# Splitting the second layer's first operands inside the first layer's last body but one

## The diff under test

In body 11 of 13 of layer 0 (`ROUNDING`) ScalarE now rounds the first two batches' inputs of layer 1 and the weight columns of `q0`, `k0` and `v0`; VectorE and GpSimd subtract. The rounded values go to new tensors `zu` and `first_hi`, which lie where layer 0's `wqkv`, `wao`, `wq`, `wkv` and `cT` lay. The load of the first context rows is issued earlier. Layer 1 has 10 parts left, splits two of them ahead of its first step, and takes `q0`, `k0` and `v0` from `first_hi`. `vpg` of the third stage moves to where `wih0` lies.

```diff
+        with ExitStack() as c:
+            zu = [c.enter_context(nc.sbuf_tensor(f"zu{p}", [P, 2, 2, 2, P], F32R)) for p in ("h", "l")]
+            first_hi = c.enter_context(nc.sbuf_tensor("first_hi", [P, 4, 4, P], F32R))
...
+        ROUNDING = BODIES - 2
+        def early(w):
+            return (w[:, 0:2 * NQ].rearrange("p (t c) -> p t c", t=2)[:, :, 0:P],
+                    w[:, 2 * NQ:2 * NQ + D].rearrange("p (t c) -> p t c", t=2))
...
 # GpSimd
+            def early_rests():
+                for n in (2, 3):
+                    for k, (low, raw) in enumerate(zip(early(lows[n]), early(raws[n]))):
+                        pool.wait_ge(early_hi, 4 * k + n + 1)
+                        pool.tensor_tensor(low, raw, first_hi[:, n, 2 * k:2 * k + 2, :].bitcast(F32), ALU.subtract)
...
                 units(add_mask, 7)
+                if g == ROUNDING:
+                    early_rests()
...
 # ScalarE
+            def early_rounding():
+                act.wait_ge(l1_weights_in, 64)
+                act.wait_ge(first_u_in, 16)
+                for k in range(2):
+                    for n, raw in enumerate(raws):
+                        nc.scalar.copy(first_hi[:, n, 2 * k:2 * k + 2, :], early(raw)[k]).then_inc(early_hi, 1)
+                    nc.scalar.copy(zu[0][:, k, :, :, :], early_inputs(k)).then_inc(early_zu_hi, 1)
...
                 pairs(read, -1, "k")
+                if g == ROUNDING:
+                    early_rounding()
                 pairs(read, -4, "T2")
...
 # VectorE
+            def early_rests():
+                for k in range(2):
+                    for n in range(2):
+                        dve.wait_ge(early_hi, 4 * k + n + 1)
+                        nc.vector.tensor_tensor(early(lows[n])[k], early(raws[n])[k],
+                                                first_hi[:, n, 2 * k:2 * k + 2, :].bitcast(F32), ALU.subtract)
+                    dve.wait_ge(early_zu_hi, k + 1)
+                    nc.vector.tensor_tensor(zu[1][:, k, :, :, :], early_inputs(k), zu[0][:, k, :, :, :].bitcast(F32),
+                                            ALU.subtract)
...
                 units(invert, -4)
+                if g == ROUNDING:
+                    early_rests()
...
 # layer 1
-        PARTS = ["qk0", "v0", "qk1", "qk2", "v1", "qk3", "qk4", "v2", "qk5", "qk6", "v3", "qk7"]
-        AT_ONCE = 4
+        PARTS = ["qk1", "qk2", "v1", "qk3", "qk4", "v2", "qk5", "qk6", "v3", "qk7"]
+        AT_ONCE = 2
...
 # layer 1, ScalarE, ahead of the first step
-            round_z(0)
             round_part(0)
-            round_u(0)
+            for name in AHEAD[:2]:
+                round_work(0, name)
             for n in range(1, AT_ONCE):
                 round_part(n)
-            for name in AHEAD[:2]:
-                round_work(0, name)
...
 # layer 1, VectorE, ahead of the first step
-            rest_z(0)
             rest_part(0)
-            rest_u(0)
+            for name in AHEAD[:2]:
+                rest_work(0, name)
             for n in range(1, AT_ONCE):
                 rest_part(n)
-            for name in AHEAD:
+            for name in AHEAD[2:]:
                 rest_work(0, name)
```

More of the change, by code:

```diff
@@ L104, in program @@
         first_u_in = ctx.enter_context(nc.semaphore("first_u_in"))
-        raw_place = ExitStack()
-        wz0_raw, wz1_raw, wi0_raw, wi1_raw = (raw_place.enter_context(nc.sbuf_tensor(n, [P, 3 * NQ], F32)) for n in (
-            "wz0_raw", "wz1_raw", "wi0_raw", "wi1_raw"))
+        with ExitStack() as c:
+            wz0_raw, wz1_raw, wi0_raw, wi1_raw = (sb(n, [P, 3 * NQ], c) for n in (
+                "wz0_raw", "wz1_raw", "wi0_raw", "wi1_raw"))
+        wzl0, wzl1, wil0, wil1 = (ctx.enter_context(nc.sbuf_tensor(n, [P, 3 * NQ], F32R)) for n in (
+            "wzl0", "wzl1", "wil0", "wil1"))
+        with ExitStack() as c:
+            zu = [c.enter_context(nc.sbuf_tensor(f"zu{p}", [P, 2, 2, 2, P], F32R)) for p in ("h", "l")]
+            first_hi = c.enter_context(nc.sbuf_tensor("first_hi", [P, 4, 4, P], F32R))
         l1_weights_in = ctx.enter_context(nc.semaphore("l1_weights_in"))
@@ L117, in program @@
             layer0(nc, locals())
-        raw_place.close()
-        wzl0, wzl1, wil0, wil1 = (ctx.enter_context(nc.sbuf_tensor(n, [P, 3 * NQ], F32R)) for n in (
-            "wzl0", "wzl1", "wil0", "wil1"))
+        sb("rounded_early", [P, 32 * P])
         if "B" in phases:
@@ L135, in layer0 @@
         "psum", "xs", "ident", "mean_w", "cols", "half_neg", "col"))
-    (l1_weights_in, wz0_raw, wz1_raw, wi0_raw, wi1_raw) = (v[n] for n in (
-        "l1_weights_in", "wz0_raw", "wz1_raw", "wi0_raw", "wi1_raw"))
+    (l1_weights_in, first_u_in, ub, zu, first_hi) = (v[n] for n in (
+        "l1_weights_in", "first_u_in", "ub", "zu", "first_hi"))
+    raws, lows = ([v[n + e] for n in ("wz", "wi") for e in ends] for ends in (("0_raw", "1_raw"), ("l0", "l1")))
     NB = 2
@@ L164, in event @@
             return e
-        rows = sb("rows", [P, ROWS["bvpg"]])
         wqkv = sb("wqkv", [P, 2, 3 * D])
@@ L170, in layer0 @@
         wkv = sb("wkv", [P, 2, 2 * D])
+        cT = sb("cT", [P, 2, TOK])
+        rows = sb("rows", [P, ROWS["bvpg"]])
         wco = sb("wco", [P, 2, D])
@@ L179, in layer0 @@
         lnT = [sb(f"lnT{k}", [P, 2, TOK]) for k in range(3)]
-        cT = sb("cT", [P, 2, TOK])
         qT = [sb(n, [P, 2, 2, TOK]) for n in ("qT", "cqT")]
@@ L283, in layer0 @@
             sem(f"weights_in_{n}") for n in ("cols", "rows", "qkv", "ao", "kv", "q", "co", "1", "2", "mask"))
+        early_hi, early_zu_hi = sem("early_hi"), sem("early_zu_hi")
         consts_made = sem("consts_made")
@@ L343, in wait_of, with early_inputs @@
                 eng.wait_ge(*w)
+        ROUNDING = BODIES - 2
+        def early(w):
+            return (w[:, 0:2 * NQ].rearrange("p (t c) -> p t c", t=2)[:, :, 0:P],
+                    w[:, 2 * NQ:2 * NQ + D].rearrange("p (t c) -> p t c", t=2))
+        def early_inputs(s):
+            return (ub[:, :, :] if s else xs[:, 0:NB, :]).rearrange("p b (c l) -> p c b l", c=2)
         block = ctx.enter_context(nc.Block())
@@ L396, in _ @@
             load_weights((wco, "wco_in", w_co), (w1, "w1_in", w_1), (w2, "w2_in", w_2))
-            for w, src, c in ((wz0_raw, "wz_in", 0), (wz1_raw, "wz_in", 1), (wi0_raw, "wi_in", 0),
-                              (wi1_raw, "wi_in", 1)):
-                sp.dma_start(w[:, :], v[src][c * P:(c + 1) * P, :]).then_inc(l1_weights_in, 16)
+            for n, w in enumerate(raws):
+                sp.dma_start(w[:, :], v["wi_in" if n >= 2 else "wz_in"][n % 2 * P:(n % 2 + 1) * P, :])\
+                    .then_inc(l1_weights_in, 16)
+            sp.dma_start(ub[:, :, :], v["ctx_in"].rearrange("b p d -> p b d")[:, 0:2, :]).then_inc(first_u_in, 16)
             for g in range(3, R0 + 2):
@@ L405, in _ @@
             sp.wait_ge(w_mask, 16)
[L406 to L409, removed]
         @block.gpsimd
@@ L1092 @@
 LATE_3 = ((("l2_prob", 2, 2, BANK), ("l2_pT", 2, BANK)),
-          (("x2", 2, 2, D), ("x2b", 2, 2, D), ("fin", 2, 2, D)))
+          (("x2", 2, 2, D), ("x2b", 2, 2, D), ("fin", 2, 2, D)),
+          (("vpg", 2, 2, 2, D),), ())
 def third_stage(nc, v, ctx, late, joins):
@@ L1103, in third_stage @@
     HALVES = B // 2
-    prob, pT, x2, x2b, fin = (late[n] for n in ("l2_prob", "l2_pT", "x2", "x2b", "fin"))
+    prob, pT, x2, x2b, fin, vpg = (late[n] for n in ("l2_prob", "l2_pT", "x2", "x2b", "fin", "vpg"))
     def sb(name, shape):
@@ L1121, in third_stage @@
     qk = sb("l2_qk", [P, 2, D])
-    vpg = sb("vpg", [P, 2, 2, 2, D])
     gT = sb("gT", [P, CI])
@@ L1494, in layers123 @@
         "sb", "psum", "xs", "ident", "mean_w", "half_neg", "col"))
-    (wz0_raw, wz1_raw, wi0_raw, wi1_raw, wzl0, wzl1, wil0, wil1) = (v[n] for n in (
-        "wz0_raw", "wz1_raw", "wi0_raw", "wi1_raw", "wzl0", "wzl1", "wil0", "wil1"))
+    (wz0_raw, wz1_raw, wi0_raw, wi1_raw, wzl0, wzl1, wil0, wil1, zu, first_hi) = (v[n] for n in (
+        "wz0_raw", "wz1_raw", "wi0_raw", "wi1_raw", "wzl0", "wzl1", "wil0", "wil1", "zu", "first_hi"))
     NB = 2
@@ L1535, in layers123 @@
         wz = [[high(f"wzh{c}", LATE_3[c]) for c in range(2)], [wzl0, wzl1]]
-        wi = [[sb(f"wih{c}", [P, 3 * NQ], F32R) for c in range(2)], [wil0, wil1]]
+        wi = [[high(f"wih{c}", LATE_3[2 + c]) for c in range(2)], [wil0, wil1]]
         wo = [sb("woh", [P, PAIRS, P], F32R), wol]
-        zu = [sb(f"zu{p}", [P, 2, 2, NB, P], F32R) for p in ("h", "l")]
         q = [sb(f"q{p}", [P, 2, 2, NB, P], F32R) for p in ("h", "l")]
@@ L1545, in layers123 @@
         aT = [sb(f"aT{p}", [P, 2, NB, D], F32R) for p in ("h", "l")]
-        ub, first_u_in = v["ub"], v["first_u_in"]
+        ub = v["ub"]
         y, ysq = (sb(f"l1_{n}", [P, NB, D]) for n in ("y", "ysq"))
@@ L1575, in rounded, with columns @@
             n = "v" + name[1] if name[0] == "v" else "qk" + name[1]
-            return 2 * (PARTS.index(n) + 1)
```

(26 more changed lines are left out.)

## The computation

```python
def layer0(x, ctx):                       # 16 heads of 16
    x = x + attention(split(layernorm(x) @ w_qkv), ltor_mask) @ w_ao
    x = x + attention(layernorm(x) @ w_q, ctx @ w_kv, cross_mask) @ w_co
    return x + gelu(layernorm(x) @ w1 + b1) @ w2 + b2

def layer1(z, u):                         # u is the context
    for i, (s, e) in enumerate(((0, 128), (128, 256))):
        h = einsum('od,bdl->bol', Wqkv[i], z[:, :, s:e])
        h = h + einsum('od,bdl->bol', Winj[i], u[:, :, s:e])
        chunks.append(h)
    q, k, v = split(concatenate(chunks, axis=2), 3, axis=1)
    prob = softmax(einsum('bndi,bndj->bnij', q + r_w_bias, k) * SCALE)
    x = einsum('od,bdl->bol', Wo, prob @ v) + bo + z
    return layernorm(x)                   # over the channels
```

## Where the time went without the edit

| what | value |
|---|---|
| median of 3 runs | 1287.68 us (1285.73 to 1287.99) |
| profiled execution, its own time | 1287.96 us |
| its span | 1286.2 us |
| TensorE (PE) busy | 1210.8 us, 94% |
| VectorE (DVE) busy | 927.3 us, 72% |
| ScalarE (ACT) busy | 825.9 us, 64% |
| GpSimd (POOL) busy | 548.8 us, 43% |

### One profiled run, no edit

One profiled execution on the slowest core, in us unless ns is written; L12 is line 12 of the kernel. 1 busy time (PEld: TensorE's weight loads), 2 busy tenths in 40 slices (PEclk: granted clock), 3 DMA queues, 4 the chain that ended last, 5 costly groups with the idle time before them and its releaser, 6 DMA issues.

```text
span 1286.2 us, 29854 instructions
## 1 busy us (share of the span) xinstructions
PE 1210.8 (94%) x10914; PEld 995.1 (77%) x10914; DVE 927.3 (72%) x1835; ACT 825.9 (64%) x2523; POOL 548.8 (43%) x535
## 2 busy tenths in 40 slices
PE   4798999999999869999999999999999999999997
PEld 3677787788887658888888888888888888888675
DVE  4779989889887558776666676766766766666664
ACT  4588978978986548655555555565555555565542
POOL 3456656546644126433333333334333333333443
PEclk8899999999999979999999999999999999999999
DMA  3340000000000000000000000000000100000011
GB/s 105 99 197 19 14 22 9 12 12 17 6 22 1 1 25 2 2 10 1 2 10 2 1 10 2 8 3 2 10 2 2 55 1 2 1 2 2 18 42 41
DMA packets 18575, 25.39 MB, mean 20 GB/s; under 512 B 1424, under 2 KB 17040, under 8 KB 17936
## 3 DMA queue, kind: packets, MB, share of 16 engines
q1 hardware_dynamic: 18448, 23.69, 5.6%
HBM read 21.58 MB, written 2.10 MB: 18 GB/s over the span
## 4 chain that ended last, share of the span: by engine, by line
PE 49%; ACT 7%; DVE 5%; issue 2%; ACTq 0%
PE psum L1722 11%; PE psum L1768 8%; PE psum L1752 8%; PE psum L1740 7%; PE psum L1726 5%; ACT prob L1861 4%; PE psum L1777 3%; ACT pT L1870 1%; DVE l_neg_max L1950 1%; PE psum L1258 1%; PE psum L1322 1%; PE psum L1793 1%; ACT aTh L1876 1%; DVE aTl L1966 1%; PE psum L1272 1%
## 5 line engine op out<-in xcount | busy, mean ns | idle before, releaser
L1664 POOL TENSOR_TENSOR prob<-prob,l_z_inv 128x512 f32<-128x512 f32 x256 | 261.0, 1040 | 440.5 <-DVE l_z_inv L1956 440.5
L1861 ACT ACTIVATE prob<-psum,l_neg_max 128x256 f32<-128x256 f32 x512 | 235.6, 472 | 228.0 <-DVE l_neg_max L1950 227.9
L752 ACT ACTIVATE ring_e<-ring_e,neg_max 128x128 f32<-128x128 f32 x512 | 164.2, 406 | 15.1 <-DVE neg_max L921 15.0
L1950 DVE TENSOR_REDUCE l_neg_max<-psum 128x2 f32<-128x512 f32 x256 | 163.8, 681 | 10.8 <-PE psum L1740 10.8
L1752 PEld LDWEIGHTS psum<-ident,prob 128*128 128x128 f32 x1024 | 109.8, 141 | 49.0 <-issue 45.0
L1768 PE MATMUL psum<-pT,vs 128*64 128x256 f32 x1024 | 138.8, 391 | 3.7 <-DVE aTl L1966 3.5
L1752 PE MATMUL psum<-ident,prob 128*128 128x128 f32 x1024 | 139.9, 280 | 0.0
L459 POOL TENSOR_TENSOR ring_e<-ring_e,cross_add 128x512 f32<-128x512 f32 x64 | 85.7, 1356 | 91.4 <-DVE ring_e L916 91.4
L1961 DVE COPY pT<-psum 128x512 f32<-128x512 f32 x128 | 88.0, 688 | 45.5 <-PE psum L1752 45.3
L459 POOL TENSOR_TENSOR ring_e<-ring_e,self_add 128x512 f32<-128x512 f32 x64 | 85.9, 1356 | 64.0 <-DVE ring_e L916 63.3
L1966 DVE TENSOR_TENSOR aTl<-psum,aTh 128x256 fp32r<-128x256 f32 x128 | 54.3, 425 | 74.6 <-ACT aTh L1876 74.6
(11 more groups left out here) (190 smaller groups left out, 3181.2 us busy)
## 6 DMA issues: line engine op xcount, KB each, us to landing
wz_raw<-wz_in SPq DMA_DIRECT2D x2, 1536.0 KB, 14.3
wi_raw<-wi_in SPq DMA_DIRECT2D x2, 1536.0 KB, 20.1
x_in<-x SPq DMA_DIRECT2D x8, 256.0 KB, 2.8
cT<-ctxT SPq DMA_DIRECT2D x8, 256.0 KB, 2.8
w<-w_in SPq DMA_DIRECT2D x2, 1024.0 KB, 8.5
l_ub<-ctx_in SPq DMA_DIRECT2D x8, 256.0 KB, 2.8
cg<-ctx_in SPq DMA_DIRECT2D x4, 512.0 KB, 4.2
out<-fin SPq DMA_DIRECT2D x8, 256.0 KB, 2.1
```

The lines of the kernel that those rows point to most:

```text
L752: last = nc.scalar.activation(e, e, ACT.Exp, bias=neg_max[:, n % RE, h:h + 1])
L1664: pool.tensor_tensor(e, e, z_inv[:, t % RE, h, :].unsqueeze(2).broadcast_to([P, 2, D]), ALU.mult)\
L1861: last = nc.scalar.activation(prob[:, t % RE, h, qt * D:(qt + 1) * D], score_bank[h][:, qt * D:(qt + 1) * D], ACT.Exp, bias=neg_max[:, t % ...
L1950: nc.vector.tensor_reduce(neg_max[:, t % RE, h, :], score_bank[h].rearrange("p (t c) -> p t c", t=2), AX.X, ALU.max, negate=True).then_inc ...
```

## Expected

The prediction took layer 1's opening, where TensorE waits for split operands, as the cost. The first normalisation moving from 484.10 to about 480 leaves 4.2 us after the give-back: 1287.7 - 4.2 = 1283.5 us, between 1281.3 and 1285.6.

## Measured

About level: a run takes 0.33% less time than it did.

The changed kernel takes 1281.18 us (median of 10 runs, 1278.75 to 1284.52), the kernel before 1286.7 us in the 10 runs set beside it. The estimated ratio is 0.9967 with a 95% interval of 0.9956 to 0.9977, which is 4.2 us (3.0 to 5.7) of 1286.7; it is not the plain ratio of the two medians, which lie 5.5 us apart, still within that interval. Forecast were 1283.5 us and a gain of 4.2 us.

The account below looks back on a forecast made before the run.

Parts of the forecast that it names:

- TensorE starts 3.4 us sooner: Layer 1's opening: with operands split beforehand, TensorE can start near 470.6 us instead of 474.0, 3.4 us sooner.
- First scores 5 us sooner, or more if the clock stays up: Layer 1's opening: first scores near 476 instead of about 481.1 us, 5 us earlier, more if the shorter gap keeps TensorE's clock up.
- The reason given for the late scores: Layer 1's opening: VectorE subtracts three more parts, 5.23 us, ahead of q0's low half, holding value projection and first scores.
- the term of 1.6 us for the order: Layer 1's opening: only one part ahead of q0's low half, counted within the 5 us for first scores beyond the start's 3.4.
- Part is given back at the output weights' subtraction: Layer 1's opening: transfer, cast (1.04 us) and GpSimd's subtraction (2.39) precede the first normalisation; it moves 484.10 to about 480, leaving 4.2.
- What is saved stays saved: Layer 1 from about 490 us: TensorE is busy almost without a gap, so the opening's saving remains.
- The added work costs layer 0 nothing: Layer 0's body 11: about 3.7 us on ScalarE, 2.9 on VectorE, 3.7 on GpSimd fit waits of 5.70, 4.72, 9.38.
- the way to the other side: Layer 0's end: ScalarE's and GpSimd's pieces slow each other, delaying the last MLP chain 5 us or more; about 1289 us; slower 0.04.

## Afterwards

### Why the prediction was right, and where a term was off

The prediction gave 1283.5 us and 4.2 us less than before; measured were a ratio of 0.9967 (0.9956 to 0.9977), 4.2 us. That the two agree to a tenth is luck: the interval is 3.0 to 5.7 us, the median of the 10 runs, 1281.18 us, lies 2.3 us under the forecast and 0.1 us under the stated range of 1281.3 to 1285.6, and two terms of the forecast were off against each other, as shown below.

In this part the join is ScalarE's first instruction of layer 1, the first scores are the first product of k and q in layer 1, the first normalisation is GpSimd's first product of probabilities and inverse sums, and the mean of round 0 is the first matmul of the layer norm over the first two batches.

**The main cause.** The kernel is faster because the first operands of layer 1 are already split when the engines join, so that TensorE starts 0.56 us after the join instead of 3.83, and finds its clock still high. With the splitting put back behind the join, and all else of the change kept, the kernel took 1.0006 of the time before (0.9997 to 1.0014), and the mean of round 0 came 41.28 us after the join instead of 36.04. Of those 5.24 us, 3.27 are the start, and 1.97 are the same 24 matmuls of q0 and k0, 5.08 us at a granted clock of 0.59 and 3.11 us at 1.00.

**TensorE starts 3.4 us sooner.** Right: 3.27 us (3.83 to 0.56 us after the join).

**First scores 5 us sooner, or more if the clock stays up.** The size was right, 5.47 us (10.88 to 5.41 us after the join), and so was the condition, but the clock was no extra: the 5 us needed it. Of the two clock levels, 1.2 and 2.4 GHz, the stretch behind the join before was mostly the lower: 0.60 granted over 8 us, and 0.50 over the 4 us of them in which TensorE ran, after it had stood still for 4.66 us. After the change it stands still for 1.39 us, and 1.00 is granted. The Trainium skill, "TensorE: Matmul & The Clock Gate", section "What's actually happening", says that the default state is throttled and that activity releases it; the traces agree, at 0.50 against 1.00. An estimate from the runs: had the 24 matmuls still taken 5.08 us instead of 3.11, the first scores would have come 3.5 us sooner (5.47 less 1.97), and the mean of round 0 2.8 us (4.81 less 1.97).

**The reason given for the late scores was only a part of the reason.** The prediction named VectorE's 5.23 us of subtractions in front of q0's low half, the link that the chain of waits showed, and took from fewer parts ahead of it what its 5 us have beyond the 3.4 of the start, 1.6 us. With only the order changed, so that q0 and k0 came after two parts instead of four, the first scores came just 0.5 us sooner (10.41 us), because TensorE's own 5.14 us at the low clock lay close behind; and the parts, moved back, delayed the first normalisation from 13.92 to 16.42 us and made the kernel slower, ratio 1.0017 (1.0008 to 1.0027). So the term of 1.6 us for the order was worth 0.5 us, and the clock, which the forecast left at "or more", brought 2.0. The chain named the last wait, not the size of what its removal brings.

**Part is given back at the output weights' subtraction.** Right in place and about in size: the scores gained 5.47 us, the first normalisation 4.63 (forecast: 4.2), so 0.8 us went there. The path was nearly the named one of transfer, cast and subtraction: the cast ended at 472.48 us, but GpSimd was still at the low half of another part, and its queue set the start at 472.76, 0.3 us later. With that subtraction moved behind step 1 the normalisation did come 0.85 us sooner, 8.44 us after the join instead of 9.29, and then waited for VectorE's inverse sums.

**What is saved stays saved.** Right: 4.81 us at the mean of round 0 (40.85 to 36.04 us after the join), and from there to the end 775.2 us before and 775.1 after.

**The added work costs layer 0 nothing.** Nearly; this small term was mis-sized. From the MLP product of body 11 to the join, without the last 32 matmuls, the stretch was 22.91 us before (470.18 - 437.66 - 9.61), 23.13 after and 22.92 with the early work taken out again: it costs 0.2 us. With the 4.81 us of the opening that leaves 4.6 us, inside the measured 3.0 to 5.7. The holes were wide enough: 2.42 us of ScalarE's 5.70, 1.85 of VectorE's 4.72 and 6.50 of GpSimd's 9.38 are left. But GpSimd's four subtractions began at 435.86, VectorE's last layer norm of layer 0 at 435.92, and its two instructions took longer beside them. In the view of one source line (duration in ns as least/median/most), before and with the change:

```profile
L850 DVE TENSOR_SCALAR ln<-x,mean_var,rstd x2: 407/411/415, 439.7 to 440.1; 128x256 f32<-128x256 f32 x2
```

```profile
L887 DVE TENSOR_SCALAR ln<-x,mean_var,rstd x2: 810/810/811, 435.9 to 436.7; 128x256 f32<-128x256 f32 x2
```

Then with the early work put back behind the join, and with ScalarE's early casts done twice, where only one of GpSimd's subtractions (0.73 us) lies beside the first of the two:

```profile
L883 DVE TENSOR_SCALAR ln<-x,mean_var,rstd x2: 408/410/411, 436.0 to 436.4; 128x256 f32<-128x256 f32 x2
```

```profile
L891 DVE TENSOR_SCALAR ln<-x,mean_var,rstd x2: 401/610/818, 440.1 to 440.9; 128x256 f32<-128x256 f32 x2
```

So it is GpSimd's subtractions that double the length. The prediction had summed the engines' holes one by one, and had pieces that slow each other only as the way to the other side (there ScalarE's and GpSimd's), at 5 us or more. That the hole itself is real was shown by doing ScalarE's casts twice: 8.37 us of casts in a hole of 5.7 moved the join by 2.3 us.

### What to carry to other kernels

Work needed right behind a join of all engines is best done ahead of it, in a hole that the timeline shows on each engine that takes part, and the gain is read from the first instructions behind the join: the shorter start and also the clock that TensorE keeps, here 3.3 and 2.0 us. Where a chain names one engine, see what lies close behind it before reordering: here the reordering alone cost 2.2 us. A long GpSimd instruction is to be placed by what VectorE does at that time, not only by GpSimd's own queue.

### What the runs showed that was not expected

GpSimd can hold up VectorE for nearly a whole instruction of its own. With the output weights' subtraction (2.57 us on GpSimd) moved beside VectorE's subtractions, one of these took 2608 ns where the shortest took 409. All 20 of that line in that kernel:

```profile
L2088 DVE TENSOR_TENSOR wzl<-wz_raw,wzh x20: 409/418/2608, 470.9 to 524.8; 128x256 fp32r<-128x256 f32 x20
```

In its old place the same GpSimd instruction (2.40 us, from 472.76) ran beside two maxima that VectorE reads from PSUM, and those took 1.29 us together; all 256 maxima of that line in the changed kernel took 671 to 693 ns each. The six subtractions of the kernel before, beside GpSimd's, took 5.31 us, 0.88 each. GpSimd's own subtractions of one shape took 724 to 1175 ns in that kernel; that VectorE made the longer ones long is likely, but no run separates it. The Trainium skill, "SBUF — State Buffer", section "Who interferes with whom", states that a VectorE instruction with two SBUF inputs contends with a GpSimd instruction that reads SBUF, and its section "Summary: rules for kernel authors" that the second to issue is blocked fully until the first finishes. The trace agrees: VectorE began 0.25 us behind GpSimd and took 2608 instead of 409 ns, until 0.3 us behind GpSimd's end. Moving that one instruction cost 2.6 us of the 4.8 gained (38.67 against 36.04 us from the join to the mean), 1.85 us of it as a wait of TensorE, after which TensorE ran at the low clock (0.50) for a while: 8 transposes in 1.97 us instead of 1.09. So here the clock fell behind a standstill of 1.85 us, while it stayed at 1.00 over the 1.39 us at the join.

The start of the kernel has a spread of its own. One matmul of body 10 of layer 0, ahead of all that the change adds, came at 428.86 us before, at 425.05 with the change, at 427.15 with only the order at the opening changed, at 425.16 with the early work put back behind the join, at 428.92 with the output weights' subtraction moved, and at 429.24 with the casts doubled. It goes with the clock granted in the first 100 us, in the same order 0.90, 0.97, 0.91, 0.97, 0.90 and 0.90. Here are the windows from 50 to 100 us of the kernel with the output weights' subtraction moved and then of the changed one:

```profile
50.00:100.00 50.00, 41.16 (x449) 32.56 (x448) 41.20 (x71) 37.97 (x107) 31.03 (x29) 0.90 0.52 198
```

```profile
50.00:100.00 50.00, 40.16 (x500) 31.64 (x499) 43.24 (x78) 40.98 (x115) 31.92 (x30) 0.97 0.52 198
```

Both run the same instructions up to layer 1, and reach the mark 3.9 us apart; 29 runs of the kernel before spread from 1283.46 to 1288.35 us, and 10 of the changed one from 1278.75 to 1284.52, so the fastest lie 4.7 us apart. The two traces alone, 1286.2 and 1277.0 us of span, would have put 9.2 us down to the change. What sets the clock at the start, no run here shows.
